# Block 1's heads: one-hot products for the output, or indirect DMAs through DRAM

## What was changed

Block 1's output stays with positions on partitions. TensorE transposes `res` group by group (`turn`, 16 transposes of 128x128, between block 0's end and block 1's first convolution groups), ScalarE copies the result to `columns`, and SyncE's queue stores it to DRAM as `x1_columns` (512 positions x 512 tokens, 1 MB). GpSimd then issues four indirect DMAs that gather the permuted rows into `picked`. The heads' output is added to `picked` straight from PSUM, and four indirect DMAs issued by GpSimd scatter the rows (2 KB each) to the output, now laid out 512 x 512. The one-hot matrix `scatter`, the 32 products with it, `y_hi`, `y_lo` and the last sums with `res` are gone. The order of `permute`, `heads_up` and `heads_down` on TensorE is another. A padding tensor puts the next tensor of SBUF, the first of the large ones, on a multiple of 2048 bytes; the small tensors are placed ahead of it. The host transposes the output's layout.

```diff
@@ -179,8 +185,17 @@
     G = nc.gpsimd
 
     with ExitStack() as top:
+        used = [FIRST_BYTE]
+
         def sb(name, shape, dt=F32, c=top):
+            if c is top:
+                used[0] += -(-4 * math.prod(shape[1:]) // 32) * 32
             return c.enter_context(nc.sbuf_tensor(name, shape, dt))
+
+        def align(name):
+
+            if used[0] % LINE:
+                sb(name, [P, (LINE - used[0] % LINE) // 4])
 
         bank = [top.enter_context(nc.psum_tensor(f"bank{i}", [P, 512], F32)) for i in range(8)]
...
@@ -228,6 +244,15 @@
         tab = sb("tab", [P, BLOCKS, NTAB, TB])
         tg = sb("tg", [P, BLOCKS, NTAB, SUBS])
         bt = sb("bt", [P, BLOCKS, 3, SUBS])
+        xin = sb("xin", [P, TB, NBLK + 2])
+        wide = SUBS * SEG
+        net_one, net_two, net_sum = (sb(f"net_{n}", [P, wide * w]) for n, w in (("one", NY), ("two", NY), ("sum", NY)))
+        pcol_i = sb("pcol_i", [P, J], I32)
+        poscol = sb("poscol", [P, J])
+        bd = sb("bd", [P, LAYERS * KT, P])
+        compact = [sb(f"compact_{L}", [P, LAYERS * KT, CH]) for L in range(BLOCKS)]
+        ends = sb("ends", [P, 2, SUBS, 2, J])
+        align("to_line")
 
...
         lift2b = [t[KT * CH:P] for t in lift2w]
         lift3a = [t[:, LIFT3A:LIFT3B] for t in lifts]
         lift3b = [t[:, LIFT3B:LIFT_COLS] for t in lifts]
-        bd = sb("bd", [P, LAYERS * KT, P])
-        compact = [sb(f"compact_{L}", [P, LAYERS * KT, CH]) for L in range(BLOCKS)]
-        ends = sb("ends", [P, 2, SUBS, 2, J])
 
         h = sb("h", [P, 4, TOK])
...
@@ -296,8 +311,7 @@
             with ExitStack() as second:
                 tp = sb("tp", [P, J, TOK], F32, second)
                 hid1 = sb("hid1", [P, NH, TOK], F32, second)
-                y_hi = sb("y_hi", [P, J, TOK], F32R, second)
-                y_lo = sb("y_lo", [P, J, TOK], F32R, second)
+                picked = sb("picked", [P, J, TOK], F32, second)
 
         class Link:
...
@@ -926,11 +940,10 @@
                 load_blocks(1)
                 store_x1(3)
                 load_blocks(2)
-                y_rows = out.rearrange("b c j n -> (b c) (j n)")
-                for s in range(SUBS):
-                    sp.wait_ge(N.out_ready, s + 1)
-                    sp.dma_start(y_rows[s * P:(s + 1) * P, :], res[:, s, :]).then_inc(N.out_done, 16)
-                sp.wait_ge(N.out_done, 16 * SUBS)
+                sp.wait_ge(N.columns_ready, SUBS)
+                sp.dma_start(x1_columns.rearrange("(n j) t -> n (j t)", j=J), columns[:].rearrange("n j t -> n (j t)")
+                             ).then_inc(N.columns_out, 16)
+                sp.wait_ge(N.out_done, 16 * J)
 
             @block.gpsimd
             def _(pool):
...
@@ -949,18 +962,23 @@
                 for c in range(UBUFS, NF):
                     piece_low(pool, c)
                     if c == 2 * UBUFS:
-                        pool.wait_ge(N.perm_in, 16 * 4)
+                        pool.wait_ge(N.perm_in, 16 * 3)
                         G.tensor_copy(prow[:], prow_i[:]).then_inc(N.perm_float, 1)
-                        G.tensor_copy(pcol[:], pcol_i[:]).then_inc(N.perm_float, 1)
 
                 pool.wait_ge(S.piece_lo, NF)
-                pool.wait_ge(N.perm_float, 2)
+                pool.wait_ge(N.perm_float, 1)
                 for j in range(J):
                     G.tensor_scalar(gather[:, j, :], prow[:], poscol[:, j:j + 1], None,
                                     ALU.is_equal).then_inc(N.onehot, 1)
-                for j in range(J):
-                    G.tensor_scalar(scatter[:, j, :], posrow[:], pcol[:, j:j + 1], None,
-                                    ALU.is_equal).then_inc(N.onehot, 1)
+                pool.wait_ge(N.columns_out, 16)
+                for q in range(J):
+                    G.indirect_dma_start(picked[:, q, :], None, x1_columns,
+                                         bass.IndirectOffsetOnAxis(ap=pcol_i[:, q:q + 1], axis=0)
+                                         ).then_inc(N.picked, 16)
+                for q in range(J):
+                    pool.wait_ge(N.out_ready, q + 1 + (q == J - 1))
+                    G.indirect_dma_start(out, bass.IndirectOffsetOnAxis(ap=pcol_i[:, q:q + 1], axis=0),
+                                         picked[:, q, :], None).then_inc(N.out_done, 16)
 
             @block.tensor
             def _(pe):
...
                     last.then_inc(S.acc_ready, 1)
 
+                def turn(g):
+
+                    pe.wait_ge(S.out_ready, g + 1)
+                    if g >= len(turn_banks):
+                        pe.wait_ge(N.columns_ready, g - len(turn_banks) + 1)
+                    for j in range(J):
+                        last = nc.tensor.transpose(turn_banks[g % len(turn_banks)][:, P * j:P * (j + 1)],
+                                                   res[:, g, P * j:P * (j + 1)], ident)
+                    last.then_inc(N.turned, 1)
+
                 todo = [(g, b) for g in range(SUBS) for b in range(GB)]
+                turn(0)
+                turn(1)
                 for stage, n in enumerate(BETWEEN):
                     for g, b in todo[sum(BETWEEN[:stage]):sum(BETWEEN[:stage]) + n]:
                         convolve(pe, 1, g, [b])
                     if stage < 5:
                         net_products(pe, 1, stage + 1)
+                    if stage < 2:
+                        turn(stage + 2)
                 add_edges(pe, 1, range(SUBS - 1))
                 for g, b in todo[sum(BETWEEN):]:
                     convolve(pe, 1, g, [b])
                 add_edges(pe, 1, [SUBS - 1])
 
-                def permute(q):
-
-                    if q >= 2:
+                def permute(q, parts=(0, 1)):
+
+                    if q == 0:
+
+                        pe.wait_ge(N.columns_ready, SUBS)
+                    if q >= 2 and 0 in parts:
 
                         pe.wait_ge(N.t_ready, q - 1)
                     halves = [slice(hh * HN, (hh + 1) * HN) for hh in range(2)] if q == 0 else [slice(0, TOK)]
-                    for part, z in enumerate((z_hi, z_lo)):
+                    for part in parts:
                         for hh, own in enumerate(halves):
                             if q == 0:
                                 pe.wait_ge((N.z_high, N.z_ready)[part], SUBS // 2 * (hh + 1))
                             for j in range(J):
-                                last = MM(perm_banks[q % 2][:, own], gather[:, j, P * q:P * (q + 1)], z[:, j, own],
+                                last = MM(perm_banks[q % 2][:, own], gather[:, j, P * q:P * (q + 1)],
+                                          (z_hi, z_lo)[part][:, j, own],
                                           start=(part == 0 and hh == 0 and j == 0),
                                           stop=(part == 1 and hh == len(halves) - 1 and j == J - 1))
-                    last.then_inc(N.perm_ready, 1)
+                    if 1 in parts:
+                        last.then_inc(N.perm_ready, 1)
 
                 def heads_up(q):
 
...
@@ -1116,53 +1153,29 @@
                     pe.wait_ge(N.act_done, HPQ * (q + 1))
                     if n >= 2:
 
-                        pe.wait_ge(N.y_ready, n - 1)
+                        pe.wait_ge(N.out_ready, n - 1)
                     for r in range(HPQ):
                         h = HPQ * q + r
                         last = MM(sum_banks[n % 2][CH * r:CH * (r + 1), own], hd[:, h, :], hid1[:, h % NH, own],
                                   start=True, stop=True)
                     last.then_inc(N.sum_ready, 1)
 
-                def permute_back(q, s):
-
-                    pe.wait_ge(N.y_ready, q + 1 + (q == J - 1 and P * s >= HN))
-                    if q == 0:
-                        pe.wait_ge(N.onehot, 2 * J)
-
-                        pe.wait_ge(N.t_ready, s + 3) if s < 2 else pe.wait_ge(N.act_done, HEADS - 4 + s - 1)
-                    for y in (y_hi, y_lo):
-                        last = MM(out_banks[s][:, :], y[:, q, P * s:P * (s + 1)], scatter[:, q, :],
-                                  start=(q == 0 and y is y_hi), stop=(q == J - 1 and y is y_lo))
-                    if q == J - 1:
-                        last.then_inc(N.acc_ready, 1)
-
                 pe.wait_ge(N.onehot, J)
                 permute(0)
-                permute(1)
+                permute(1, [0])
                 pe.wait_ge(N.up_in, 16)
                 heads_up(0)
+                permute(1, [1])
                 permute(2)
                 heads_up(1)
+                permute(3)
+                heads_up(2)
                 pe.wait_ge(N.hd_in, 16)
                 heads_down(0)
-                permute(3)
-                heads_up(2)
                 heads_down(1)
-                permute_back(0, 0)
-                permute_back(0, 1)
                 heads_up(3)
-                heads_down(2)
-                permute_back(1, 0)
-                permute_back(1, 1)
-                heads_down(3)
-                heads_down(4)
```

(77 more changed lines are left out.)

## The computation

```python
x = x + ffn0(cond0(x, style))          # block 0: gate/up/down with SiLU, over the 512 positions
x = x + ffn1(cond1(x, style))          # block 1: 16 heads over the 512 positions

def ffn1(x, up, down, perm):           # up 16 x 32 x 128, down 16 x 128 x 32, perm of 512
    t = x.reshape(b * l, 512)[:, perm].reshape(b * l, 16, 32)
    t = gelu(einsum('bhd,hdm->bhm', t, up))
    t = einsum('bhm,hmd->bhd', t, down).reshape(b * l, 512)
    return t[:, argsort(perm)]
```

## Baseline

| what | us |
|---|---|
| time, median of 3 runs | 193.62 (193.51 to 193.89) |
| the profiled execution's own time | 193.38 |
| its span, slowest core (core 4) | 191.5 |
| spans of the 8 cores | 188.4 to 191.5 |
| TensorE matmul, busy | 181.6 (95%) |
| VectorE, busy | 76.4 (40%) |
| ScalarE, busy | 56.2 (29%) |
| GpSimd, busy | 70.8 (37%) |

### Its profile

One profiled execution on the slowest core, in us unless ns is written; L12 is line 12 of the kernel. 1 busy time (PEld: TensorE's weight loads), 2 busy tenths in 40 slices (PEclk: granted clock), 3 DMA queues, 4 the chain that ended last, 5 costly groups with the idle time before them and its releaser, 6 DMA issues.

```text
span 191.5 us, 2595 instructions; the slowest of 8 cores (188.4 to 191.5 us)
## 1 busy us (share of the span) xinstructions
PE 181.6 (95%) x996; PEld 138.9 (73%) x996; DVE 76.4 (40%) x192; ACT 56.2 (29%) x100; POOL 70.8 (37%) x73
## 2 busy tenths in 40 slices
PE   7599999998999999999999999999999999999891
PEld 7427648977788888888888888777889997644280
DVE  7855679356423330303123031242323647312314
ACT  6240293006214323343214121104000044176600
POOL 3587550099104467365270639990000000000000
PEclk9955999999999999999999999999999999999998
DMA  5489628906089994523400000000252300000005
GB/s 143 157 204 297 239 72 242 294 29 191 14 193 376 223 309 150 164 46 122 123 0 0 0 0 3 0 0 0 104 157 72 110 0 3 0 0 0 0 3 219
DMA packets 13212, 20.40 MB, mean 107 GB/s; under 512 B 1712, under 2 KB 8496, under 8 KB 12944
## 3 DMA queue, kind: packets, MB, share of 16 engines
q1 hardware_dynamic: 10640, 13.75, 24.2%
q10 hardware_dynamic: 2560, 6.49, 11.0%
HBM read 14.21 MB, written 2.10 MB: 85 GB/s over the span
## 4 chain that ended last, share of the span: by engine, by line
PE 84%; DVE 7%; ACT 3%; DMA 2%; issue 1%; DVEq 0%; SPq 0%; ACTq 0%
PE bank L872 16%; PE bank L873 16%; PE bank L874 15%; PE bank L800 8%; PE bank L1098 3%; PE bank L614 3%; DVE rows L777 3%; PE bank L1134 3%; PE bank L524 3%; PE bank L1111 2%; PE bank L525 2%; DMA style<-in_style 2%; ACT hid L1218 2%; PE bank L518 2%; PE bank L808 1%; PE bank L1122 1%
## 5 line engine op out<-in xcount | busy, mean ns | idle before, releaser
L868 POOL TENSOR_TENSOR u_lo<-raw,u_hi 128x1024 fp32r<-128x1024 f32 (+1 forms) x11 | 26.6, 2414 | 49.2 <-ACT d_hi L862 37.9
L872 PE MATMUL bank<-z_hi,u_hi 128*128 128x512 f32 (+1 forms) x84 | 33.3, 396 | 0.0
L873 PE MATMUL bank<-z_lo,u_hi 128*128 128x512 f32 (+1 forms) x84 | 33.3, 396 | 0.0
L874 PE MATMUL bank<-z_hi,u_lo 128*128 128x512 f32 (+1 forms) x84 | 33.3, 396 | 0.0
L1284 DVE TENSOR_TENSOR hid<-hid,bank 128x512 f32<-128x512 f32 (+1 forms) x11 | 7.6, 687 | 59.0 <-PE bank L874 59.0
L800 PE MATMUL bank<-taps,xin 128*126 128x128 f32 (+1 forms) x192 | 23.8, 277 | 0.0
L800 PEld LDWEIGHTS bank<-taps,xin 128*126 128x126 f32 (+1 forms) x192 | 22.2, 190 | 1.5 <-issue 1.4
L874 PEld LDWEIGHTS bank<-z_hi,u_lo 128*128 128x128 f32 (+1 forms) x84 | 15.6, 186 | 4.1
L873 PEld LDWEIGHTS bank<-z_lo,u_hi 128*128 128x128 f32 (+1 forms) x84 | 15.6, 186 | 4.0
L872 PEld LDWEIGHTS bank<-z_hi,u_hi 128*128 128x128 f32 (+1 forms) x84 | 15.6, 185 | 3.9
L1199 ACT ACTIVATE hid<-bank 128x512 f32<-128x512 f32 (+1 forms) x11 | 6.6, 598 | 39.7 <-PE bank L874 35.3
(11 more groups left out here) (153 smaller groups left out, 255.2 us busy)
## 6 DMA issues: line engine op xcount, KB each, us to landing
raw<-in_gu ACTq DMA_DIRECT2D x7, 512.0 KB, 6.4
raw<-in_dn ACTq DMA_DIRECT2D x7, 256.0 KB, 7.0
raw<-in_gu SPq DMA_DIRECT2D x3, 512.0 KB, 8.1
taps<-taps SPq DMA_DIRECT2D x8, 192.0 KB, 3.4
taps<-taps SPq DMA_DIRECT2D x4, 288.0 KB, 3.3
xin<-in_xc SPq DMA_DIRECT2D x1, 1024.0 KB, 8.3
res<-in_xr SPq DMA_DIRECT2D x1, 1024.0 KB, 5.4
x_rows<-res SPq DMA_DIRECT2D x4, 256.0 KB, 2.6
```

The lines of the kernel that those rows point to most:

```text
L868: last = G.tensor_tensor(low, src, high.bitcast(F32), ALU.subtract)
L872: MM(dst, a_hi, b_hi, start=first, stop=False)
L873: MM(dst, a_hi, b_lo, start=False, stop=False)
L874: return MM(dst, a_lo, b_hi, start=False, stop=final)
```

## A guess before measuring

Taken as bound by TensorE where the change acts: last sum near 180.7 + 1.8 = 182.5 us, then a 4.5 us scatter, span near 187.0 instead of 191.5, time 189.1 us, range 186.5 to 192.4.

## On the chip

Run time went down by 2.7%.

The changed kernel takes 188.85 us, the median of 4 executions (187.53 to 191.45), against 193.56 us before (193.36 to 193.89, 4 executions). The ratio is 0.9725, with a 95% interval of 0.9682 to 0.9768: faster by 2.3 to 3.2%. The execution of 191.45 us is left out of the ratio, since every comparison here leaves out executions over 1.5% above the fastest of their kernel and those in which one die ran over 1% longer than the other at a lower granted clock. The others still lie between 187.53 and 189.32, where those before lay within 0.53 us of each other.

A forecast was written before the change was run, and what follows sets the result against it.

The forecast's parts named there:

- the 32 products with the one-hot matrix `scatter` and the last sums with `res`: Behind block 1's last heads: leaving the path, a tail of 4.32 us and last sums of 1.89 us.
- The alignment: Block 0's matmuls: placing large tensors on multiples of 2048 bytes was expected to bring nothing.
- The 1 MB store and the gathers: Residual's way through DRAM to `picked`: over 15 us of slack, so off the path.
- The 16 transposes: TensorE, before and among block 1's convolutions: 1.8 us added, on the path.
- The heads: Block 1's heads run against ScalarE, 16 Gelus in 8.3 us; last sum in `picked` near 180.7 + 1.8 = 182.5 us.
- The first Gelu: ScalarE in the heads: first Gelus some 1 us sooner, as half of `permute(1)` comes behind `heads_up(0)`.
- The gaps: ScalarE's waits where the third group's `heads_up` and `heads_down(0)` come late, each about one 1.11 us group.
- The tail: From the last sum to the end: 4.5 us estimated with GpSimd's scatter, against 3.4 us before.
- a tail 6 us dearer than estimated: Output scatters: GpSimd's indirect DMAs much dearer than a plain store, time about 195 us; slower overall had 0.14.

## Review

### Why the prediction came out right in the sum and wrong in two steps

The prediction was 189.1 us (186.5 to 192.4); measured were 188.85 us and a ratio of 0.9725. The main cause of the outcome is the one that it named: the 32 products with the one-hot matrix `scatter` and the last sums with `res` no longer stand behind the last heads. From the first product with `gather` to VectorE's last sum the kernel took 27.1 us before and 20.1 after. With the new placement alone that stretch stayed at 27.1 us, and with TensorE's old order put back into the changed kernel it stayed at 19.9, so neither of these made it. The traces show where it went: behind the last product of the heads 6.8 us passed before and 0.55 us now, 6.3 of the 7.0 us. No kernel was run that drops the products and nothing else. Point by point:

- **The alignment was expected to bring nothing, "since the matmuls of block 0 run back to back". This step failed.** Back to back is no floor where each instruction has a duration that can change. Products that moved `z_hi` took a median of 397 ns and now take 389. With the placement alone the kernel took 191.56 us against 193.28, and with only `z_hi`, `z_lo` and the five tensors behind them shifted by 96 bytes 191.60 against 193.60. What costs is that `z_hi` and the weights it meets start at different offsets in SBUF: with all large tensors shifted together by 160 bytes the median stayed at 389 ns, with `z_hi` and `z_lo` alone there it was 397. The medians were there to be compared in the old trace: 396 ns for the products on `z`, 389 for those of the same shape on `d_hi`.
- **The 1 MB store and the gathers were taken as off the path, with 15 us of slack. This step failed for the gathers.** They did land in time: the data were never waited for. But where GpSimd issued them, from 152 us on, some of cores 4 to 7 started a copy on ScalarE late, by up to 2.1 us: 12 of 48 cores in six kernels, against none of 40 in the kernels that issue no gathers there. In the clearest case TensorE's clock fell to 0.50 behind it, for 6.8 us. Held back until VectorE's first copy to `tp`, at 162 to 166 us, they let the kernel take 187.42 us, a ratio of 0.9619 to the kernel before, against 0.9725 (measured on another chip). Slack of the data isn't slack of the instruction that moves it.
- **The 16 transposes were priced at 1.8 us, all on the path.** They are busy for 1.76 us. Taken out with the whole residual's path, the two stretches that hold them shorten by 1.3 us on core 4, so 1.8 was 0.5 too much. With the placement alone, the slowest core waited 0.9 us for `xin` at the place where the first 8 stand.
- **The heads were laid end to end to 19.1 us from the first product with `gather` (161.6 to 180.7).** They took 20.1. The first Gelu did start sooner, 4.5 us behind that product instead of 5.4. The gaps were mis-sized: ScalarE stands idle for 1.96, 2.41 and 1.27 us between its four groups of Gelus, 5.6 us, where the sum had two of 1.1 us. Nor do the forecast's named terms add up to its 19.1 us: 4.4 us to the first Gelu, 8.3 of Gelus, 2.2 of gaps and some 1.7 behind the last Gelu (as the trace has it) are 16.6 us. The other 2.5 were in the figure without a reason and hid most of the missing gaps, which was luck.
- **The tail was put at 4.5 us, with 3.4 before.** Counted from the last sum it took 3.9, with 2.8 before. The growth of 1.1 us that it forecast is what came. The figure was high because 3.4 us was misread: the chain before shows three of the four last sums, to 188.07 us, and the fourth ended at 188.66. The other way, a tail 6 us dearer than estimated and some 195 us, didn't come. GpSimd is busy for 0.98 us with each scatter, and issues the last one at 182.10, 0.56 us behind the last sum. The Trainium skill, page "DMA: Bandwidth & Descriptors", section "Latency and other measured facts", puts the first byte of a DMA issued by GpSimd at about 1 us and that of one from SyncE or ScalarE at about 0.6 us. The trace agrees in direction: the tail grew by 1.1 us, in which the 0.56 us to the issue are contained.

The errors went in both directions. The span was forecast at 187.0 us, and the slowest core of the profiled execution, on which no step was late, took 185.4. The forecast was too slow by 1.7 us for the placement, 0.5 for the transposes and 0.6 for the tail, and too fast by 1.0 us for the heads and 0.4 for a later start of block 0's products. These come to 1.4 us, and 1.6 is the difference. The median of the executions, 188.85 us, lies 1.3 us above the profiled one, which brought it next to the 189.1. Late cores may account for that, but this wasn't shown. So the sum came within 0.3 us by luck: one effect at nothing and one term without a reason stood against each other.

### What to carry to other kernels

Compare the median duration of one instruction form across its operands. If the same shape takes 397 ns on one tensor and 389 on another, look at where the tensors start in SBUF relative to the weights they are multiplied with, before any other work is tried on a TensorE-bound stage. A one-hot product behind the last stage can be replaced by a row-wise indirect DMA even though that makes the last transfer 1 us longer, as it took 6 us off the path. Place indirect DMAs by what else must start while GpSimd issues them (here holding them back by some 10 us took the late starts away), and read every core, since the one that is held up sets the time.

### What the hardware showed that was not expected

- A float32 product of 512 columns took 389 ns where the moved operand and the weights started at the same offset from a multiple of 2048 bytes in each partition, whatever it was (0, 64, 160, 224 or 256), and 396 to 397 ns with 160 against 256 and with 160 against 0. The offsets are worked out from the sizes of the tensors in the order of their declaration. Why the difference of the offsets counts was not tested. The Trainium skill, page "SBUF — State Buffer", section "Operand start alignment", asks of a float32 operand a start at a multiple of 4 bytes; every placement here meets that.
- With GpSimd's indirect DMAs being issued, ScalarE started up to 2.1 us after its operand's last product had ended, though its queue had nothing else to do. In the clearest case the trace puts the wait down to "remote", which names no engine, and elsewhere to the product that had long ended. In the six kernels with early gathers, 11 of the 12 cores among 4 to 7 that issued the first gather before that product ended were late, and 1 of the 12 that issued it after. None of the five cores among 0 to 3 that issued it before was, and none of 8 with the gathers held back. By what path they hold up another engine's start, and why only there, is open.
- In that clearest case TensorE was busy for 2.14 of the 3 us from 155 us on and for 1.54 of the next 3. The granted clock was 1.00 in the first of these stretches, 0.72 in the second and 0.50 in the 3 us behind them, though TensorE was busy for all of these, and it was back at 1.00 from 167 us on.
